# Start-up loads of a two-layer decoder: rope query and key weights first on two queues, the context weights last, and their splitting moved behind the context units

## Chip, cores and metric

The kernel runs on the 8 cores of one Trainium2 chip, each with two of the sixteen batch elements and its own copy of the same program; no core waits for another. The metric is the device time in microseconds (us) of the slowest core. Lower is better.

## What is computed

A decoder of two layers on `x` of 16 x 256 x 128, with a context `ctx_1024` of 16 x 1601 x 128, in float32:

```python
x = _layernorm(x + _L0_attn_ref(x, ...))            # 16 heads of 8, rotary embedding on q and k
x = _layernorm(x + _L0_xattn_ref(x, ctx_1024, ...)) # 16 heads of 64 over 1601 context rows
x = _layernorm(x + _L0_ffn_ref(x, ...))
x = _layernorm(x + _L1_attn_ref(x, ...))            # 16 heads of 8
x = _layernorm(x + _L1_xattn_ref(x, ctx_1024, ctx_1024, ...))  # 16 heads of 8 over the context
x = _layernorm(x + _L1_ffn_ref(x, ...))             # 8 experts, one for each row
```

The part that matters here is the first line and the preparation of the second:

```python
q = (x @ Wq + bq); k = (x @ Wk + bk); v = (x @ Wv + bv)
o1 = x1 * c - x2 * s        # apply_rope on q and on k, pairs of columns
o2 = x1 * s + x2 * c
out = softmax(q @ k.T / sqrt(8)) @ v
# for the second line, independent of x:
k = context @ Wk            # 128 x 1024
v = context @ Wv            # 128 x 1024
```

## The kernel before

The program is a row of stages written by hand for five engines: rope attention, 64-dimension ("wide") attention, chunked attention, cross attention, experts. Each of the first four is `attention8` or `wide_attention`, a block in which every engine has its own list of instructions and waits on semaphores.

**Units.** The work around the attention proper is cut into units, tuples such as `("X",)`, `("Q", 0)`, `("K", 3)`. Each engine walks the same list of units and does its part of each: `pe_unit`, `act_unit`, `dve_unit`, `pool_unit`. A unit's product goes from the tensor engine (PE) through one of three shared banks (5, 6, 7) that a planner hands out in turn in the order of the list. For the rope stage, X turns `x` of one batch element (transposes, L598); ScalarE (ACT) copies it out (L631); `("Q", g)` and `("K", g)` multiply it by the weights and by the weights with swapped pairs (L601); VectorE (DVE) adds the biases and multiplies by cosine and sine (L689, L691) into a slot of its own for Q and one for K, and waits for `op_ready` before it overwrites a slot (L687 and L688); GpSimd (POOL) adds the two halves and splits the sum into a high and a low part (L650 to L662). SyncE (SP) then spreads the queries with four small DMAs a group (L577). `("V",)` is the values (L605, L725).

**Units beside.** In the rope stage the keys and values of the wide stage are made from the context in between. Their units: `("W",)` splits the two 128 x 1024 weights `wk` and `wv` into a half-precision high part (ACT, L288) and a low part (DVE, L309) and has no part on PE and no bank; `("C", i)` turns 512 context rows (PE L262, ACT L293, DVE L314); `("K", p, i, b)` and `("V", half, t, b)` multiply the split weights with the turned context (PE L271 and L280) and are taken out by ACT (L299, L303) and DVE (L323). PE's part of a V or K waits until both low parts are made. 20 per cent of them go into the prologue of the stage, mixed with the rope units of the first batch element by `mixed` (L93); the rest go between the attention steps. The list is `made` in `decoder` (L1992 to L1994), and `W` is its first.

**Order of the loads.** SP issues, in this order: `x` of batch element 0, the identity, the half-precision identity (both on the semaphore `constants_loaded`), then in `made.load` thirteen rope operands on one semaphore (bq, bk, lo, bv, wq, wqs, wk, wks, cos, sin, bqs, bks, wv), then wo and bo, then `x` of batch element 1 (L869 to L877, L566). ACT issues, before its first computation, the wide stage's `wk` and `wv` (512 KB each) and then the context (12 x 128 rows, then 65 rows; L241 to L247). PE's first X waits for `x` and both identities; its first Q waits for all thirteen operands:

```python
        if u == ("Q", 0) and b < 0:
            pe.wait_ge(w_ld, weights)
```

ACT and SP take their DMAs in program order, and an engine that issues a DMA does nothing else until it is issued. `prologue` (L815) lists the units of the first batch element with the first fifth of the units beside, X first or W first, as `mixed` puts them.

The functions that the change touches, with the line numbers of the profile:

## Time and profile before

| | |
|---|---|
| time, median of 3 runs (lowest to highest) | 897.89 us (896.22 to 898.01) |
| the profiled execution | 895.91 us |
| its span on the slowest core (core 5) | 894.1 us |
| spans of the other cores | 889.2 to 893.5 us |
| busy over the span | PE 745.6, DVE 650.8, ACT 546.4, POOL 410.3 us |
| mean granted clock of PE, core 5 | 0.932 |
| moved over the span | 15.14 MB |

The span is from the first to the last instruction of a core; 1.8 us of the execution lie around it. The page divides the span in 40 slices of 22.35 us. Busy times of the engines overlap and don't add up to the span; what counts for a change is which wait ends last at the place that it touches. A DMA has two times: when its engine issued it, and when it landed. In the rows, L12 is a line of the kernel before, PEld is a weight load of PE, and an engine's name with a q (ACTq, SPq) is its sequencer, which issues DMAs. `room` and `wide_whole` are large buffers: the rope operands and their products lie in `room`, the context and the wide weights in `wide_whole`.

### The profile page before, as it was taken

Reading aid. Unit: us, or ns where it says so; the run is one execution under the profiler, and the core shown is the slowest. Engines: PE = TensorE matmul, PEld = TensorE weight load, DVE = VectorE, ACT = ScalarE, POOL = GpSimd, SP = SyncE. Lnnn points to the kernel's source line nnn. Section 1 sums busy time; section 2 is a strip of 40 time slices with the busy share of each in tenths; the row PEclk is TensorE's granted clock in tenths of the full one; section 3 lists DMA queues with packets and bytes.
Section 4 is the critical chain, followed back from the end, with each engine's and each line's share of the span. In section 5 each row is a group of like instructions: output and inputs, shape, how many; then the busy total and the mean of one; then the engine's idle time right before and its main releaser. Section 6 shows DMA issues by size and latency. Waiting matters only on the chain. (4 is left out here: it accounts for less than half of the span.)

```text
span 894.1 us, 16134 instructions; the slowest of 8 cores (889.2 to 894.1 us)
## 1 busy us (share of the span) xinstructions
PE 745.6 (83%) x5660; PEld 359.6 (40%) x5660; DVE 650.8 (73%) x1348; ACT 546.4 (61%) x1030; POOL 410.3 (46%) x353
## 2 busy tenths in 40 slices
PE   2677875898889999999979955795899999999795
PEld 1333321344444555655535642442233333332342
DVE  2666867788887888788885847886887888981344
ACT  1244663377777788778758401491277777677594
POOL 4712430466666666566667724542012236200363
PEclk9989996899999999999999985897599999999798
DMA  6010002000000000000000001100010001100000
GB/s 176 13 40 5 30 1 72 1 1 1 1 1 1 1 1 1 1 1 1 1 1 1 15 1 36 26 2 12 1 33 28 28 28 60 37 1 1 1 1 12
DMA packets 17518, 15.14 MB, mean 17 GB/s; under 512 B 4596, under 2 KB 13558, under 8 KB 17438
## 3 DMA queue, kind: packets, MB, share of 16 engines
q1 hardware_dynamic: 14800, 11.65, 4.7%
q10 hardware_dynamic: 2638, 2.46, 1.1%
q8 instruction: 45, 0.74, 0.4%
q14 instruction: 35, 0.29, 0.1%
HBM read 12.27 MB, written 0.26 MB: 14 GB/s over the span
## 5 line engine op out<-in xcount | busy, mean ns | idle before, releaser
L1546 POOL TENSOR_TENSOR wide_acc<-wide_acc,exps 128x512 f32<-128x512 f32 (+1 forms) x164 | 209.4, 1277 | 91.8 <-ACT exps L1480 79.9
L1023 ACT ACTIVATE exps<-banks 128x512 f32<-128x512 f32 (+1 forms) x272 | 154.0, 599 | 115.7 <-PE banks L935 113.7
L1578 DVE TENSOR_REDUCE wide_mpart<-banks 128x1 f32<-128x400 f32 (+1 forms) x256 | 138.7, 572 | 48.5 <-PE banks L1356 36.6
L1480 ACT ACTIVATE exps<-banks 128x512 f32<-128x512 f32 (+1 forms) x208 | 122.2, 597 | 71.5 <-PE banks L1378 61.8
L1112 DVE TENSOR_REDUCE cross_mpart<-banks 128x1 f32<-128x400 f32 (+1 forms) x256 | 132.3, 569 | 31.3 <-PE banks L912 27.7
L1390 PE MATMUL banks<-exps,values 128*64 128x256 f32 (+1 forms) x832 | 111.3, 392 | 0.0
L1356 PE MATMUL banks<-keys,wide_Q 128*128 128x400 f16 (+1 forms) x256 | 85.6, 356 | 28.5 <-DVE wide_mpart L1578 20.8
L1377 PE MATMUL banks<-wide_Q,keys 128*128 128x256 f16 (+1 forms) x416 | 103.6, 276 | 3.5 <-ACT exps L1480 1.8
L1378 PE MATMUL banks<-wide_Q,wide_whole 128*128 128x256 f16 (+1 forms) x416 | 103.4, 276 | 0.0
L912 PE MATMUL banks<-keys,queries_apart 128*128 128x400 f16 (+1 forms) x256 | 84.6, 365 | 12.9 <-PEq L865 8.7
L935 PE MATMUL banks<-queries_apart,keys 128*128 128x512 f16 (+1 forms) x208 | 79.8, 391 | 5.8 <-DVEq L1136 2.8
L479 POOL TENSOR_TENSOR keys<-cross_raw,cross_hi 128x512 f16<-128x512 f32 (+1 forms) x32 | 30.2, 946 | 118.1 <-ACT cross_hi L472 117.7
L323 DVE TENSOR_TENSOR keys<-banks,keys 64x512 f16<-64x512 f32 (+1 forms) x128 | 73.5, 574 | 13.5 <-ACTq L300 9.9
L299 ACT ACTIVATE keys<-banks 64x512 f16<-64x512 f32 (+1 forms) x128 | 63.9, 499 | 26.5 <-PE banks L271 25.0
L1498 ACT ACTIVATE wide_whole<-keys 64x512 f16<-64x512 f16 (+1 forms) x128 | 68.7, 537 | 6.8 <-PEq L865 4.1
L948 PE MATMUL banks<-exps,values 128*32 128x256 f32 (+1 forms) x832 | 67.6, 397 | 0.0
L1390 PEld LDWEIGHTS banks<-exps,values 128*64 128x64 f32 (+1 forms) x832 | 51.4, 136 | 36.6 <-issue 19.1
L1356 PEld LDWEIGHTS banks<-keys,wide_Q 128*128 128x128 f16 x256 | 23.7, 98 | 82.6 <-DVE wide_mpart L1578 56.7
L280 PE MATMUL banks<-wide_wv_parts,contextT 128*128 128x512 f16 (+1 forms) x156 | 44.2, 395 | 10.2 <-DVEq L1148 3.3
L1377 PEld LDWEIGHTS banks<-wide_Q,keys 128*128 128x128 f16 (+1 forms) x416 | 41.4, 100 | 25.4 <-ACT exps L1480 6.9
L912 PEld LDWEIGHTS banks<-keys,queries_apart 128*128 128x128 f16 x256 | 22.9, 99 | 71.0 <-DVE cross_mpart L1112 48.8
L1378 PEld LDWEIGHTS banks<-wide_Q,wide_whole 128*128 128x128 f16 (+1 forms) x416 | 41.6, 100 | 15.7 <-issue 0.5
(231 smaller groups left out, 1164.5 us busy)
## 6 DMA issues: line engine op xcount, KB each, us to landing
moe_whole<-in_moe_w SPq DMA_DIRECT2D x16, 256.0 KB, 3.0
wide_whole<-in_ctx ACTq DMA_DIRECT2D x1, 768.0 KB
wide_whole<-in_ctx SPq DMA_DIRECT2D x1, 768.0 KB
wide_whole<-in_wide_wk ACTq DMA_DIRECT2D x1, 512.0 KB, 6.6
wide_whole<-in_wide_wv ACTq DMA_DIRECT2D x1, 512.0 KB, 8.8
queries_apart<-room SPq DMA_DIRECT2D x32, 16.0 KB, 1.8
room<-in_wide_wq SPq DMA_DIRECT2D x1, 512.0 KB, 3.6
wide_wo<-in_wide_wo SPq DMA_DIRECT2D x1, 512.0 KB, 3.4
```

Source lines behind the costliest of these rows:

```text
L323: nc.vector.tensor_tensor(K1[o, u[1] % 4, i, a:z], M(b, u)[r, 0:z - a], K1[r, u[1] % 4, i, a:z], ALU.subtract)
L912: last = nc.tensor.matmul(out[:, 0:z - a], QZ[:, par, 4 * g + j, t * 128:t * 128 + 128], KO[:, par, g, a:z], start=True, stop=True, skip_g ...
L935: nc.tensor.matmul(psB[0:kn[kt], i], KO[:, par, g, kt * 128:kt * 128 + kn[kt]], QZ[:, par, 4 * g + 2 * i:4 * g + 2 * i + 2, :], start=True ...
L1023: nc.scalar.activation(P[0:kn[kt], (g * STEPS + s) % 8].rearrange("p j q -> p (j q)"), psB[0:kn[kt], s % 2], ACT.Exp, scale=SCALE).then_in ...
L1112: nc.vector.tensor_reduce(mpart[:, t, j, part:part + 1], k.ps[:, score_banks[ch % AB], 0:cuts[part + 1] - cuts[part]], AX.X, ALU.max).then ...
L1356: nc.tensor.matmul(k.ps[:, SCORE_BANKS[ch % AB], 0:z - a], Q1[:, p % 4, i, t * 128:t * 128 + 128], K1[:, p % 4, i, a:z], start=True, stop= ...
L1377: nc.tensor.matmul(out, K1[:, p % 4, i, ks], Q1[:, p % 4, i, :], start=True, stop=False, skip_group_check=True)
L1378: last = nc.tensor.matmul(out, K2[:, p % 2, i, ks], Q2[:, p % 4, i, :], start=False, stop=True, skip_group_check=True)
L1390: last = nc.tensor.matmul(psO[i * DQ:(i + 1) * DQ, 0:S], V[0:kn[t], t, (2 * p + i) * DQ:(2 * p + i + 1) * DQ], P[0:kn[t], (p * KT + t) % 8 ...
L1480: nc.scalar.activation(P[0:kn[t], (p * KT + t) % 8].rearrange("k i q -> k (i q)"), psB[0:kn[t], (p * KT + t) % 2], ACT.Exp, scale=SCALE).t ...
L1546: nc.gpsimd.tensor_tensor(out[0:kn[t]], out[0:kn[t]], exps_of(p, t)[0:kn[t]], ALU.add).then_inc(p_summed, 1)
L1578: nc.vector.tensor_reduce(mpart[:, t, 1 - i, part:part + 1], k.ps[:, SCORE_BANKS[ch % AB], 0:cuts[part + 1] - cuts[part]], AX.X, ALU.max). ...
```

## The change

Four edits.

1. The rope operands have three semaphores in place of one: wq, wqs, bq, bqs, cos, sin and lo count as query loads, wk, wks, bk and bks as key loads, and only bv and wv stay on the old one. Within each of the two groups the widest comes first.
2. The query loads follow the identity on SP's queue, ahead of the half-precision identity, which gets a semaphore of its own (waited for by the first transpose of the maxima). The key loads are the first four DMAs that ACT issues.
3. ACT then issues the context, and the wide stage's `wk` and `wv` last (they were first).
4. `W` stands behind the four units C in the list, and the prologue keeps X ahead of all (`own[:1]`), so that W comes behind C3 instead of ahead of X. PE's first C waits for the identity too, since X no longer vouches for it.

```diff
@@ wide_context: pe_unit
         if u[0] == "C":
             if u[1] == 0:
                 pe.wait_ge(c_ld, (b + 2) * 32)
+                if b < 0:
+                    pe.wait_ge(k.const_ld, 16)
@@ attention8_operands
+    q_w_ld, k_w_ld = (sem("query_weights_loaded"), sem("key_weights_loaded")) if rope else (None, None)
+    q_loads, k_loads = [], []
...
-        loads.append((t, src))
+        first = {"wq": q_loads, "wqs": q_loads, "bq": q_loads, "bqs": q_loads, "cos": q_loads, "sin": q_loads, "lo": q_loads,
+                 "wk": k_loads, "wks": k_loads, "bk": k_loads, "bks": k_loads} if rope else {}
+        first.get(name, loads).append((t, src))
...
+    def load_first(eng, which, at):
+        for t, src in which:
+            eng.dma_start(t, src).then_inc(at, 16)
+
+    def load_queries(eng):
+        load_first(eng, sorted(q_loads, key=lambda x: -x[1].shape[-1]), q_w_ld)
+
+    def load_keys(eng):
+        load_first(eng, sorted(k_loads, key=lambda x: -x[1].shape[-1]), k_w_ld)
...
         if u == ("Q", 0) and b < 0:
+            if rope:
+                pe.wait_ge(q_w_ld, 16 * len(q_loads))
+            else:
+                pe.wait_ge(w_ld, weights)
+        if rope and u == ("K", 0) and b < 0:
+            pe.wait_ge(k_w_ld, 16 * len(k_loads))
+        if rope and u[0] == "V" and b < 0:
             pe.wait_ge(w_ld, weights)
         if u[0] == "X":
             if rope:
                 pe.wait_ge(k.x_ld[b + 1], 16)
-                pe.wait_ge(k.const_ld, 32)
+                pe.wait_ge(k.const_ld, 16)
...
+        if rope and u == ("Q", 0) and b < 0:
+            pool.wait_ge(q_w_ld, 16 * len(q_loads))
         pool.wait_ge(raw_ready, raw_no(b, u) + 1)
...
-        if u in (("Q", 0), ("K", 0)) and b < 0 or u == ("V",):
+        if rope and u == ("Q", 0) and b < 0:
+            dve.wait_ge(q_w_ld, 16 * len(q_loads))
+        elif rope and u == ("K", 0) and b < 0:
+            dve.wait_ge(k_w_ld, 16 * len(k_loads))
+        elif u in (("Q", 0), ("K", 0)) and b < 0 or u == ("V",):
             dve.wait_ge(w_ld, weights)
@@ attention8
-    prologue = mixed([] if prologue_made else [u for s in setups for u in s if u not in made_before], besides[0])
+    own = [] if prologue_made else [u for s in setups for u in s if u not in made_before]
+    prologue = own[:1] + mixed(own[1:], besides[0])
@@ the sync engine
                     sp.dma_start(k.ident[:], k.ident_src).then_inc(k.const_ld, 16)
-                    sp.dma_start(k.ident16[:], k.ident16_src).then_inc(k.const_ld, 16)
+                    made.load_queries(sp)
+                    sp.dma_start(k.ident16[:], k.ident16_src).then_inc(k.const16_ld, 16)
@@ max_rows
                     pe.wait_ge(mx_ready, G + 1)
+                    if rope and G == 0:
+                        pe.wait_ge(k.const16_ld, 16)
@@ the scalar engine, ahead of its first unit
+                if rope:
+                    made.load_keys(act)
@@ decoder
             def load_context(act):
+                context.load(act, 0)
                 context.load_weights(act)
-                context.load(act, 0)
...
-            made = [(-1, u) for u in [("W",)] + turned + made]
+            made = [(-1, u) for u in turned + [("W",)] + made]
```

What this moves, as the two programs' instructions stand on the engines. On ACT, from its first instruction to the first value taken out; `room<-banks` is the copy of X, `contextT` the units C, `wide_wk_parts` and `wide_wv_parts` the two high parts of W. Before:

```order
L241 DMA wide_whole<-in_wide_wk 128x1024
L242 DMA wide_whole<-in_wide_wv 128x1024
L246 DMA wide_whole<-in_ctx 128x12x128
L247 DMA wide_whole<-in_ctx 65x128
L288 ACT_TABLE_LOAD
L288 ACTIVATE wide_wk_parts<-wide_whole 128x1024
L288 ACTIVATE wide_wv_parts<-wide_whole 128x1024
L631 ACTIVATE room<-banks 128x256
L293 ACTIVATE contextT<-banks 128x512 x3
L293 ACTIVATE contextT<-banks 128x65
L303 ACTIVATE values<-banks 128x512
```

With the change:

```order
L577 DMA room<-in_rope_wk 128x512
L577 DMA room<-in_rope_wks 128x512
L577 DMA rope_bk<-in_rope_bk 128x4
L577 DMA rope_bks<-in_rope_bks 128x4
L247 DMA wide_whole<-in_ctx 128x12x128
L248 DMA wide_whole<-in_ctx 65x128
L242 DMA wide_whole<-in_wide_wk 128x1024
L243 DMA wide_whole<-in_wide_wv 128x1024
L655 ACT_TABLE_LOAD
L655 ACTIVATE room<-banks 128x256
L296 ACTIVATE contextT<-banks 128x512 x3
L296 ACTIVATE contextT<-banks 128x65
```

ACT issues eight DMAs in place of four; the context's two come fifth and sixth in place of third and fourth, with smaller loads ahead of them, and the two ACTIVATEs of W leave the head of the list for the place right behind the last C.

On DVE, from the last memset of the start to the first wide key; `rope_bq` and `rope_bk` mark the rope units Q and K (two rows each), `contextT` the units C, `wide_wk_parts` and `wide_wv_parts` the two low parts of W. Before:

```order
L1171 MEMSET room 128x64
L309 TENSOR_TENSOR wide_wk_parts<-wide_whole,wide_wk_parts 128x1024
L309 TENSOR_TENSOR wide_wv_parts<-wide_whole,wide_wv_parts 128x1024
L314 TENSOR_TENSOR contextT<-banks,contextT 128x512
...
L314 TENSOR_TENSOR contextT<-banks,contextT 128x65
L689 SCALAR_TENSOR_TENSOR room<-banks,rope_bk,room 128x256
L691 SCALAR_TENSOR_TENSOR room<-banks,rope_bks,room 128x256
L725 TENSOR_TENSOR room<-banks,rope_bv 128x32x8
L323 TENSOR_TENSOR keys<-banks,keys 64x512 x2
```

With the change:

```order
L1208 MEMSET room 128x64
L317 TENSOR_TENSOR contextT<-banks,contextT 128x512
...
L317 TENSOR_TENSOR contextT<-banks,contextT 128x65
L719 SCALAR_TENSOR_TENSOR room<-banks,rope_bk,room 128x256
L721 SCALAR_TENSOR_TENSOR room<-banks,rope_bks,room 128x256
L312 TENSOR_TENSOR wide_wk_parts<-wide_whole,wide_wk_parts 128x1024
L312 TENSOR_TENSOR wide_wv_parts<-wide_whole,wide_wv_parts 128x1024
L755 TENSOR_TENSOR room<-banks,rope_bv 128x32x8
L326 TENSOR_TENSOR keys<-banks,keys 64x512 x2
```

The two low parts go from the head of the list to between the unit K1 and the rope values. On PE one pair of neighbours is exchanged behind K1 (the rope values' two matmuls now come ahead of the first wide value's three), POOL's list is as before, and SP's is the order told above.

## Rows read from the trace of the kernel before

**Rows 1.** The page: PE and the DMA engines in 40 slices of the span.

```profile
PE   2677875898889999999979955795899999999795
...
DMA  6010002000000000000000001100010001100000
```

**Rows 2.** Timeline, PE: X, first C, first Q (start, us, engine, line).

```profile
10.91 0.66 PE L598 MATMUL banks<-identity,x 128*128 128x128 f32 x2 [10.91 <-DMA identity<-in_ident]
...
15.46 1.11 PE L262 MATMUL banks<-identity,wide_whole 128*128 128x128 f32 x4 [3.89 <-DMA wide_whole<-in_ctx]
...
19.62 2.05 PE L601 MATMUL banks<-room 128*128 128x256 f32 x4 [3.04 <-DMA rope_wv<-in_rope_wv]
```

**Rows 3.** Timeline: W on ACT and DVE, the first to start 11.01.

```profile
11.01 1.04 ACT L288 ACTIVATE wide_wv_parts<-wide_whole 128x1024 f16<-128x1024 f32 x1
11.13 1.23 DVE L309 TENSOR_TENSOR wide_wk_parts<-wide_whole,wide_wk_parts 128x1024 f16<-128x1024 f32 x1 [7.72 <-ACT wide_wk_parts L288]
...
12.28 1.22 DVE L309 TENSOR_TENSOR wide_wv_parts<-wide_whole,wide_wv_parts 128x1024 f16<-128x1024 f32 x1
```

**Rows 4.** Timeline: first wide value, K1 on DVE, first wide key on PE.

```profile
27.27 0.81 PE L280 MATMUL banks<-wide_wv_parts,contextT 128*128 128x512 f16 x3
...
27.80 0.48 DVE L689 SCALAR_TENSOR_TENSOR room<-banks,rope_bk,room 128x256 f32<-128x256 f32 x1 [0.33 <-POOLq L674]
...
28.12 0.60 ACT L303 ACTIVATE values<-banks 128x512 f32<-128x512 f32 x1 [2.11 <-PE banks L280]
28.20 0.48 DVE L691 SCALAR_TENSOR_TENSOR room<-banks,rope_bks,room 128x256 f32<-128x256 f32 x1
...
28.73 0.82 PE L271 MATMUL banks<-contextT,wide_wk_parts 128*128 128x512 f16 x3 [0.20 <-ACT values L303]
```

**Rows 5.** Timeline: DVE's first wide key and Q2, POOL's Q2, the first exponential.

```profile
30.91 1.40 DVE L323 TENSOR_TENSOR keys<-banks,keys 64x512 f16<-64x512 f32 x2 [1.61 <-ACTq L300]
...
32.50 0.48 DVE L689 SCALAR_TENSOR_TENSOR room<-banks,rope_bq,room 128x256 f32<-128x256 f32 x1 [0.19 <-issue]
...
33.50 0.73 POOL L650 TENSOR_TENSOR room<-room 128x256 f32<-128x256 f32 x1 [0.80 <-DVEq L693]
...
46.21 0.60 ACT L1023 ACTIVATE exps<-banks 128x512 f32<-128x512 f32 x1 [9.21 <-PE banks L935]
```

**Rows 6.** DMA queues, 2 to 7 us (packets, MB, share); q1 is SP's, q10 ACT's.

```profile
DMA packets 499, 0.94 MB, mean 189 GB/s; under 512 B 29, under 2 KB 303, under 8 KB 499
...
q10 hardware_dynamic: 211, 0.80, 63.2%
q1 hardware_dynamic: 288, 0.14, 15.0%
```

**Rows 7.** DMA queues, 7 to 11 us.

```profile
q10 hardware_dynamic: 1273, 0.85, 79.7%
q1 hardware_dynamic: 706, 0.16, 22.1%
```

**Rows 8.** DMA queues, 11 to 15 us.

```profile
DMA packets 1258, 1.29 MB, mean 322 GB/s; under 512 B 214, under 2 KB 842, under 8 KB 1258
...
q1 hardware_dynamic: 827, 1.08, 77.4%
q10 hardware_dynamic: 431, 0.21, 22.8%
```

**Rows 9.** Timeline of the issues: the longest on ACT; SP's ninth and tenth.

```profile
2.16 3.49 ACTq L247 DMA_DIRECT2D wide_whole<-in_ctx  x1
...
6.63 1.16 SPq L566 DMA_DIRECT2D room<-in_rope_wqs  x1
...
7.83 1.99 SPq L566 DMA_DIRECT2D room<-in_rope_wk  x1
```

**Rows 10.** DMA issues of the first 30 us: KB, us from issue to landing.

```profile
room<-in_rope_wqs SPq DMA_DIRECT2D x1, 256.0 KB, 7.5
```

**Rows 11.** Window of 2 us: PE, PEld, DVE, ACT, POOL busy, then granted clock.

```profile
42.00:44.00 2.00, 0.21 (x3) 0.13 (x2) 1.50 (x4) 0.00 (x0) 1.27 (x2) 0.50 0.14 34
```

More of the change, by code:

```diff
@@ L159, in core_buffers @@
     k.free = [c.enter_context(nc.semaphore(f"bank_free{i}")) for i in range(len(SHARED_BANKS))]
+    k.const16_ld = c.enter_context(nc.semaphore("identity16_loaded"))
     k.const_ld = c.enter_context(nc.semaphore("constants_loaded"))
@@ L735, in attention8_operands @@
     made.pe, made.act, made.dve, made.pool = pe_unit, act_unit, dve_unit, pool_unit
+    made.load_queries, made.load_keys = load_queries, load_keys
     made.load, made.spread, made.groups, made.scores_wait = load, spread_queries, len(q_ld), scores_wait
```

## Prediction, on record before the changed kernel was run

> **What bounds the kernel at the place of the change.** I read the page of the profile first. PE's first slice of 22 us is the emptiest of its 40 (2 tenths), while the DMA engines are at 6 tenths in it and nearly idle later [rows 1]. So the start is bound by loading. Next, the timeline of that slice: PE does three things in the first 20 us and waits for a load ahead of each, 10.9 us for the identities, 3.9 for the context, 3.0 for the last of the thirteen rope operands. The first C runs from 15.46 to 16.57, the first Q (Q0) starts at 19.62 [rows 2]. From Q0 on nothing waits for a load of the start; it is a chain PE, DVE, POOL. K1 on DVE starts at 27.80, released by POOL (the slot of K0), and ends at 28.68; the first wide key starts on PE at 28.73, as soon as DVE has emptied the bank [rows 4]; DVE takes its low part out from 30.91 and only then does Q2, at 32.50; POOL has been idle for 0.80 us when Q2's product reaches it at 33.50; the first exponential is at 46.21 [rows 5]. All later loads are issued behind waits, so nothing downstream hangs on absolute time: what Q0 gains, less what is added between Q0 and 46.21, should reach the end in full.
>
> **What the DMA engines moved.** Up to 15 us, when the context had about landed, ACT's queue moved 0.80 + 0.85 + 0.21 = 1.86 MB in 1,915 packets, SP's 0.14 + 0.16 + 1.08 = 1.38 MB in 1,821 [rows 6 to 8]. The first 5 us run at 189 GB/s, the last 4 at 322 [rows 6, 8].
>
> **The change, part by part.**
>
> *Semaphores and order of the loads.* Q0 no longer waits for wv, bv and the keys. It still stands behind the first C on PE, so it starts 1.11 us after the context has landed, or when the query loads have, whichever is later. If the context landed no sooner, Q0 would start at about 16.6 in place of 19.62: **3.0 us earlier**.
>
> *When the context lands.* Ahead of it on ACT's queue lay 1.05 MB (two weights of 512 KB); now 0.52 MB of rope keys and 4 KB of biases. SP's queue now brings 0.79 MB of query loads ahead of the small ones. If SP's queue moves as many packets beside it as before, these are, in its new order, x, identity, all query loads, half-precision identity, bv, wv, wo and most of bo, some 1.26 MB instead of 1.38. Together 1.35 (keys and context) + 1.26 = 2.6 MB in place of 3.24. The 0.6 MB saved are worth 1.9 us at 322 GB/s and 2.4 at 250, the mean of 3.24 MB over 13 us. Against it stand 256 more packets of 16 bytes; with 1,979 packets in the 4 us of small ones [rows 7] they cost about 0.5. **The context lands 1.8 us earlier**, at 13.6 instead of 15.4. Bounds: nothing, if turns and not bytes set the pace; 2.8 us if the 0.52 MB are saved at the 189 GB/s of the first stretch [rows 6].
>
> *Whether the query loads are there.* The last is SP's ninth DMA. The ninth before, wqs, was issued at 6.63 and took 7.5 us to land, 14.1, with 0.87 MB up to it; now it is 0.96 MB up to the ninth, but 0.5 MB less on the other queue [rows 9, 10]. So about 13 to 14, at or under the 14.7 of the context plus its unit C. Q0 starts at **14.8**, 4.8 us earlier; however early the context is, it won't start before about 13.
>
> A rule of the Trainium skill (DMA: Bandwidth & Descriptors, section Issuing engines are not separate DMA queues) speaks against half of this edit: DMAs started by several engines run on the same 16 DMA engines, and it only saves issue time. The trace agrees: the shares of the two queues add up to about 100% [rows 8]. By that rule the keys on ACT's queue win nothing and lie ahead of the context; the sum above counts them there already.
>
> *The half-precision identity* leaves X's wait. X starts earlier than 10.9, but X isn't what Q0 waits for. Nothing.
>
> *W behind C3 and K1.* On ACT its two conversions of 1.04 us each fell in time that waited for loads [rows 3]; now they stand behind the last C, where ACT was idle for 2.11 us [rows 4]: hidden, if the weights have landed. On DVE the low parts took 1.23 and 1.22 us, from 11.13 to 13.50, that is 2.4 us, in idle time [rows 3]. Now they stand behind K1 on DVE. PE's first wide value waits for both, and the first wide key follows it on PE: three matmuls that take 0.81 us with their fill, 0.65 of it from one start to the next, as I estimate [rows 4]. Before, the key started 0.05 us after K1's end; now 0.1 + 2.4 + 0.65 = 3.15 after it. What is queued behind: the key's product, its low part on DVE, and behind that in DVE's order Q2, on which POOL, idle for 0.80 us already, waits [rows 5]. So it lies on the path in full: **3.1 us lost**. Nothing of it can be taken up by POOL, which only gets idler.
>
> *The wide weights last.* They need to have landed, with 1.04 and 1.22 us of work on the second, before DVE is through K1 and the first low part. K1 ends 4.8 us earlier than 28.68, at 23.9; both low parts end at 26.3; so `wv` may land until 23.9. The bytes of the start are the same, and before, the last load waited for had landed at 19.62 [rows 2]. Cover of some 4 us: nothing.
>
> *ACT's four more issues.* ACT issued its fourth DMA for 3.49 us, to 5.65, and SP's tenth took 1.99 with many outstanding [rows 9]. Four more at 0.45 and two stalls of 2 us put ACT's last issue at about 11.5 and the table load (1.28 us) at 13; X's copy is needed at 14.7. Nothing, with 1.5 us of cover.
>
> *PE's clock.* PE now idles for some 2.5 us between the rope values and the first wide value. Before, it idled for 3.9 us ahead of the first C, and that C's four transposes took 1.11 us [rows 2]; from 42 to 44 us, where it was busy for only 0.21 of 2 us, its granted clock was 0.50, the lower of the two levels, 1.2 of 2.4 GHz [rows 11]. At it the two units' 0.81 and 0.82 us could double. Bounds: 0 and 1.6 us; I take 0, since PE is idle for less time here than in either row.
>
> Sum: 3.0 + 1.8 - 3.1 = **1.7 us faster**. It is made on core 5 of the profiled execution, whose time of 895.91 us (a span of 894.1 and 1.8 around it) is 2.0 under the median of the three runs. Taken from the profiled time it gives 894.2, from the median, which I forecast, 897.89 - 1.7 = **896.2**.
>
> **Rivals.**
>
> *A. Turns, not bytes.* If the two queues share the engines packet by packet and this sets the pace, up to the context's end ACT's queue has 2,113 rows to bring instead of 1,857 (256 of weights and 1,601 of context, now with 256 of biases). For it: up to 15 us the queues moved 1,915 and 1,821 packets, nearly equal. Against: 100 packets a microsecond in the first stretch, 495 in the second, 315 in the third [rows 6 to 8], so wide packets do cost more. At the mean of both queues, 3,736 packets in 13 us, the 256 cost 0.9 us. The context then lands as before or up to 0.9 us later, and the 3.0 won and the 3.1 lost cancel: 898.0, at most 898.9. The Trainium skill (DMA: Bandwidth & Descriptors, section Queues, rings and completion order) states such turns, a packet of one queue and then the next.
>
> *B. ACT is held at its last issues (slower).* The two 512 KB loads now stand behind 1,600 packets of the context, and ACT can't copy X out before it has issued them. For it: long issues occur on both queues where much is outstanding [rows 9]. Against: ACT's fourth issue ended at 5.65, when the context had hardly begun to move. If the issues waited until the context is through at 13.6, with up to 2 us for each, ACT would load its table at about 17 and copy X by 18.6. Q0 at 18.6 is 1.0 early, less 3.1: 2.1 slower, 900.0. It decides from a copy of X later than 18.3.
>
> *C. The full lead comes through.* If the 3.1 us of W were taken up somewhere (in the stretch to 46.21, where DVE and POOL have gaps), 4.8 remain: 893.1. Against: the chain from K1 over the wide key to Q2 has no gap.
>
> **How the numbers follow.** About 0.2%, 1.8 us, is what a measurement of this kernel can tell from no change. Forecast (1 to 3.5 us faster: from a context 1.1 us early to a Q0 at 13) 0.60, of which 0.40 lie above 1.8 (1.7 of the 2.5 us of that stretch do); A 0.22; B 0.11; C 0.05; something not named and slower 0.02. Faster 0.40 + 0.05 = 0.45; same 0.20 + 0.22 = 0.42; slower 0.13. The range reaches from C's 893.1 to just short of B, 899.6, and holds A and the bounds of the clock; 0.13 is left out above and little below.
>
> **What would show it.** Right: PE's first C at about 13.6 and Q0 at 14.8 (core 5), released by the context's unit, not by a load; DVE's low parts right behind K1 at about 24; the wide key about 3.1 us behind K1's end; the first exponential near 44.4. Wrong: a first C at 15 or later (A); ACT's table load behind 15 us (B); the low parts released by ACT or by a load, or Q2 following K1 at the old distance of 3.8 us (C).

## The result, and the profile after

The changed kernel takes **900.18 us** (median of 6 runs, 899.15 to 900.98); the kernel before, in 6 runs beside it, 895.88. The ratio is 1.0044, with a 95% interval of 1.0028 to 1.0059: **slower by 4.3 us** where 1.7 us faster was forecast, and outside the range. A pair taken later gave 1.0052 [1.0036, 1.0068]. In some executions, whatever the kernel, the cores of one die show a lower granted clock and the time is 2 to 8% longer; times, ratios and mean spans in this document leave these executions out.

The page of the slowest core (core 2; below the rows of [rows 1] again). PE's first slice is as empty as it was:

```profile
span 898.2 us, 16136 instructions; the slowest of 8 cores (896.2 to 898.2 us)
...
PE   2567876798889999999979964795899999999795
...
DMA  6010102000000000000000001100010002100000
```

The rest is read on core 5, on which the prediction was made. PE's first 40 us, from its timeline (start, us, what, idle time before it and what ended it), and SP's issue of the load that it waits for at 18.08; to set beside [rows 2, 4]:

```profile
7.17 0.66 PE L622 MATMUL banks<-identity,x 128*128 128x128 f32 x2 [7.17 <-DMA identity<-in_ident]
16.70 1.12 PE L265 MATMUL banks<-identity,wide_whole 128*128 128x128 f32 x4 [8.87 <-DMA wide_whole<-in_ctx]
18.08 2.05 PE L625 MATMUL banks<-room 128*128 128x256 f32 x4 [0.27 <-DMA rope_lo<-in_rope_lo]
...
21.43 0.60 PE L265 MATMUL banks<-identity,wide_whole 128*128 128x128 f32 x4
...
24.87 0.63 PE L629 MATMUL banks<-rope_wv,room 128*128 128x128 f32 x4
30.68 1.44 PE L283 MATMUL banks<-wide_wv_parts,contextT 128*128 128x512 f16 x3 [5.18 <-DVE wide_wv_parts L312]
31.91 1.49 PE L274 MATMUL banks<-contextT,wide_wk_parts 128*128 128x512 f16 x3
33.19 1.43 PE L625 MATMUL banks<-room 128*128 128x256 f32 x4
34.46 0.81 PE L283 MATMUL banks<-wide_wv_parts,contextT 128*128 128x512 f16 x3
```

```profile
7.99 1.50 SPq L577 DMA_DIRECT2D rope_lo<-in_rope_lo  x1
```

The first C starts at 16.70, which is 1.2 us later than before and not 1.8 earlier. Q0 starts at 18.08, 1.5 us earlier and not 4.8, and a load ends its wait: `lo`, of 1 KB. The same load ends it on all eight cores, after 0.27 to 1.73 us. Then PE idles for 5.18 us, and the first value takes 1.44 us where the one at 34.46 takes 0.81.

The same stretch on DVE and POOL, from their timelines (against [rows 3, 5]):

```profile
26.74 0.47 DVE L721 SCALAR_TENSOR_TENSOR room<-banks,rope_bks,room 128x256 f32<-128x256 f32 x1
27.36 1.57 DVE L312 TENSOR_TENSOR wide_wk_parts<-wide_whole,wide_wk_parts 128x1024 f16<-128x1024 f32 x1
28.85 1.69 DVE L312 TENSOR_TENSOR wide_wv_parts<-wide_whole,wide_wv_parts 128x1024 f16<-128x1024 f32 x1
...
34.76 1.40 DVE L326 TENSOR_TENSOR keys<-banks,keys 64x512 f16<-64x512 f32 x2 [3.89 <-ACTq L303]
36.34 0.48 DVE L719 SCALAR_TENSOR_TENSOR room<-banks,rope_bq,room 128x256 f32<-128x256 f32 x1 [0.19 <-issue]
```

```profile
27.23 0.61 POOL L679 TENSOR_TENSOR room<-room,rope_lo 128x256 f16<-128x256 f32 x1
27.99 1.47 POOL L688 TENSOR_TENSOR room<-room 128x256 f16<-128x256 f32 x1
29.73 1.38 POOL L676 TENSOR_TENSOR room<-room 128x256 f32<-128x256 f32 x1 [0.28 <-issue]
...
37.35 0.73 POOL L676 TENSOR_TENSOR room<-room 128x256 f32<-128x256 f32 x1 [4.66 <-DVEq L723]
38.22 0.61 POOL L679 TENSOR_TENSOR room<-room,rope_lo 128x256 f16<-128x256 f32 x1
38.97 0.67 POOL L688 TENSOR_TENSOR room<-room 128x256 f16<-128x256 f32 x1
```

The low parts took 1.23 and 1.22 us in [rows 3]. They now take 1.57 and 1.69, and POOL's operations beside them 1.47 and 1.38 us, about twice what the same lines take at 37.35 and 38.97.

PE's granted clock in windows of 2 us (us, busy time of PE, PEld, DVE, ACT, POOL, then the clock, the DMA share and GB/s):

```profile
26.00:28.00 2.00, 0.00 (x0) 0.00 (x0) 1.52 (x3) 0.00 (x0) 1.54 (x4) 1.00 0.07 16
28.00:30.00 2.00, 0.00 (x0) 0.00 (x0) 2.00 (x2) 0.00 (x0) 1.72 (x2) 1.00 0.00 0
30.00:32.00 2.00, 1.32 (x4) 0.53 (x5) 0.87 (x2) 0.00 (x0) 1.73 (x2) 0.65 0.09 22
32.00:34.00 2.00, 2.00 (x6) 1.22 (x5) 0.00 (x0) 1.16 (x2) 0.67 (x1) 0.50 0.05 11
```

After 5.18 us without a matmul the clock is at its lower level, 1.2 of 2.4 GHz, when the first value comes: from 30.68 to 31.90 alone the granted clock is 0.50. From 34.46 to 35.20 it is 1.00 again.

What the DMA queues moved from 2 to 7, 7 to 11 and 11 to 15 us (packets, MB, share; q10 is ACT's, q1 SP's), against [rows 6 to 8]:

```profile
q10 hardware_dynamic: 461, 0.52, 48.7%
q1 hardware_dynamic: 532, 0.42, 34.3%
```

```profile
q10 hardware_dynamic: 1325, 0.67, 59.2%
q1 hardware_dynamic: 562, 0.54, 42.7%
```

```profile
q10 hardware_dynamic: 580, 0.93, 73.3%
q1 hardware_dynamic: 429, 0.11, 15.4%
```

Up to 11 us both queues together moved 2.15 MB (1.95 before), but ACT's only 1.19 (1.65 before) and SP's 0.96 (0.30 before): SP's wide query loads, which were issued behind small ones before, now run beside the context from the start. ACT's queue had 0.5 MB less ahead of the context and lost 0.46 MB to the other queue. And from 11 to 15 us it moved 0.93 MB in 580 packets, 1.6 KB each: most of these bytes are rows of the wide weights (4 KB) and not of the context (512 bytes). By 15 us it had moved 2.12 MB; keys and context are 1.35 of them, so 0.77 MB of the two weights had passed, and the context was not whole before 16.70. They did not wait behind it. Up to 15 us both queues together moved 3.19 MB, almost the 3.24 of before: the 0.6 MB that the prediction saved went to these weights.

What the DMA issues took from issue to landing (KB, us), of all issues up to 30 us:

```profile
wide_whole<-in_wide_wk ACTq DMA_DIRECT2D x1, 512.0 KB, 8.1
wide_whole<-in_wide_wv ACTq DMA_DIRECT2D x1, 512.0 KB, 11.2
...
rope_lo<-in_rope_lo SPq DMA_DIRECT2D x1, 1.0 KB, 10.0
```

**Where the 4.3 us are.** Four times, each as the mean of the eight cores: Q0 starts, K1 ends on DVE, the first wide key starts, the first exponential starts.

| | before | after | stretch grew by |
|---|---|---|---|
| first C | 14.66 | 15.83 | |
| Q0 | 19.05 | 17.84 | -1.2 |
| K1 ends | 28.10 | 26.96 | +0.1 |
| first wide key | 28.16 | 31.66 | +4.6 |
| first exponential | 45.40 | 49.70 | +0.8 |

The sum is +4.3 at the first exponential, which is the whole difference in time. On core 5 the 4.70 us from K1's end (27.21) to the key (31.91) are 0.15 to the first low part, 3.18 for both, 0.14 to the value and 1.23 from the value's start to the key's.

### The profile page after: what moved, and what is told of

It reads as the page before. It is cut to its first block and busy times, and to the rows that moved or that the text cites. A ratio compares the mean times of both kernels' runs of the same rounds, so it can differ in the third digit from the quotient of the medians.

```text
span 898.2 us, 16136 instructions; the slowest of 8 cores (896.2 to 898.2 us)
## 1 busy us (share of the span) xinstructions
PE 749.5 (83%) x5660; PEld 361.5 (40%) x5660; DVE 649.1 (72%) x1348; ACT 546.2 (61%) x1030; POOL 412.0 (46%) x353
```

## The experiments

All times of a table row are means of the eight cores of one execution, us; the ratio is to the kernel before, run beside it. Single cores lie apart: the first C between 12.68 and 16.20 in the kernel before. In rope_first and w_behind_c0 the columns compare less directly, for there units change places ahead of them.

| kernel | first C | Q0 | K1 ends | wide key | first exp. | ratio [95%] |
|---|---|---|---|---|---|---|
| before | 14.66 | 19.05 | 28.10 | 28.16 | 45.40 | |
| changed | 15.83 | 17.84 | 26.96 | 31.66 | 49.70 | 1.0044 [1.0028, 1.0059] |
| w_late_only | 14.44 | 18.70 | 27.76 | 32.40 | 50.39 | 1.0069 [1.0056, 1.0082] |
| loads_only | 19.38 | 20.29 | 29.28 | 29.34 | 46.72 | 1.0013 [1.0004, 1.0023] |
| w_behind_c0 | 16.32 | 17.81 | 28.70 | 29.41 | 46.74 | 1.0025 [1.0014, 1.0035] |
| small_first | 14.85 | 19.05 | 28.17 | 32.87 | 50.86 | 1.0069 [1.0057, 1.0081] |
| ctx_first | 10.58 | 17.86 | 26.99 | 31.67 | 49.68 | 1.0069 [1.0052, 1.0086] |
| keys_on_sp | 16.25 | 17.16 | 26.16 | 26.22 | 43.56 | 0.9987 [0.9975, 0.9999] |
| rope_first | 21.26 | 12.03 | 22.91 | 31.58 | 47.24 | 1.0006 [0.9995, 1.0016] |
| gap_filled | 16.02 | 17.78 | 26.87 | 30.98 | 48.28 | 1.0048 [1.0036, 1.0061] |
| sem_only | 13.93 | 18.00 | 27.13 | 27.18 | 44.56 | 0.9991 [0.9975, 1.0007] |
| small_ahead | 13.56 | 15.61 | 24.74 | 24.80 | 42.10 | 0.9972 [0.9950, 0.9994] |
| changed_again | 15.90 | 17.64 | 26.74 | 31.42 | 49.47 | 1.0052 [1.0036, 1.0068] |
| gap_filled_2 | 15.82 | 17.84 | 26.94 | 31.20 | 48.60 | 1.0050 [1.0028, 1.0073] |

**The change in its two halves.** W behind the context units, in the kernel before, and nothing else:

```diff
-    prologue = mixed([] if prologue_made else [...], besides[0])
+    own = [] if prologue_made else [...]
+    prologue = own[:1] + mixed(own[1:], besides[0])
...
-            made = [(-1, u) for u in [("W",)] + turned + made]
+            made = [(-1, u) for u in turned + [("W",)] + made]
```

> The kernel before with one edit: the weight-splitting unit W behind C3 (and X ahead of all), all loads as before. Theory W (its place is the loss): with Q0 unmoved at 18 to 20.4 us, the two low parts run on DVE behind K1 beside POOL's work, 1.6 to 1.7 us each in place of 1.22, PE's first wide key starts 4.7 us behind K1's end and in the low clock, the first exponential comes about 5 us later (near 50.5 on the mean of the cores): 4.5 to 5.5 us slower than before. Rival L (the new order of the loads is the loss): within 1 us of before.

It took 902.25 us against 896.02, and the stretch from K1's end to the wide key is 4.64 us, as in the changed kernel. This half alone costs 6.2 us in time (5.0 at the first exponential). The other half, semaphores and loads of the change with W and the weights' load back at the head:

```diff
-    prologue = own[:1] + mixed(own[1:], besides[0])
+    prologue = mixed(own, besides[0])
...
+                context.load_weights(act)
                 context.load(act, 0)
-                context.load_weights(act)
...
-            made = [(-1, u) for u in turned + [("W",)] + made]
+            made = [(-1, u) for u in [("W",)] + turned + made]
```

> The changed kernel with W back at the head of the list and the wide weights back ahead of the context on ACT's queue, behind the rope keys; the query and key loads with their own semaphores stay. Theory W: the first wide key again 0.05 us behind K1's end; the context lands later than before by the 0.5 MB of rope keys ahead of it (16 to 17.5 us), Q0 right behind it at 17.3 to 18.7, so 0 to 1.5 us faster than before. Rival L: 3 us or more slower.

897.37 us against 896.02: slower than before by 1.3 us, where 0 to 1.5 us faster was expected. The rope keys on ACT's queue and the wide queries on SP's, all ahead of the context, bring the first C from 14.66 to 19.38, later than the 16 to 17.5 expected. So neither half wins anything by itself, and the two are not additive: with W late, the weights may be loaded behind the context, which gives back 3.55 us of the first C and 2.45 of Q0.

**W at a cheaper place.** The changed kernel with W right behind the first context unit:

```diff
-            made = [(-1, u) for u in turned + [("W",)] + made]
+            made = [(-1, u) for u in turned[:1] + [("W",)] + turned[1:] + made]
```

> The changed kernel with W behind C0 in place of C3; on DVE its low parts then stand behind Q0, before POOL has much to do. Theory W: the low parts take 1.22 us each where POOL is idle (up to 1.7 where it isn't) and delay K0 by 1 to 2 us, the first wide key starts within 0.5 us of K1's end, no low clock there: 2.5 to 4 us faster than the changed kernel, at or up to 1 us under before. Rival L: as the changed kernel, 4 us slower than before. It falls if the wide weights, which landed at 18 to 19.2, hold it.

The first exponential is 3.0 us earlier than in the changed kernel (46.74), the time 898.04, 2.0 us over before, where at or under it was expected. At this place W still costs: from Q0 to K1's end 10.89 us against 9.05 before, and from there to the wide key 0.71 against 0.06. Its DVE and POOL on core 5 show one low part with POOL idle at its start, and one beside POOL:

```profile
20.89 1.23 DVE L312 TENSOR_TENSOR wide_wk_parts<-wide_whole,wide_wk_parts 128x1024 f16<-128x1024 f32 x1
20.95 1.75 POOL L676 TENSOR_TENSOR room<-room 128x256 f32<-128x256 f32 x1 [11.32 <-DVEq L723]
22.03 1.75 DVE L312 TENSOR_TENSOR wide_wv_parts<-wide_whole,wide_wv_parts 128x1024 f16<-128x1024 f32 x1
22.84 1.41 POOL L679 TENSOR_TENSOR room<-room,rope_lo 128x256 f16<-128x256 f32 x1
```

DVE, which started first, took its 1.23; POOL's operation, 0.06 us later, took 1.75 and ended 0.58 us after DVE's; then DVE, second in line, took 1.75. The rows read as if whoever comes second waits for the other. The Trainium skill (SBUF — State Buffer, section Who interferes with whom) says that a VectorE instruction with two SBUF inputs contends with a GpSimd one that reads SBUF, and that issue order decides who blocks; these rows agree.

**The clock.** Matmuls without a use in PE's gap, ahead of its wait for the low parts:

```diff
                 if b < 0:
+                    if t == 0:
+                        for _ in range(22):
+                            nc.tensor.matmul(k.ps[:, WEIGHED_BANK], k.cT[:, 0, 0, 0:128], k.cT[:, 0, 0, 0:512], ...)
                     pe.wait_ge(wl_ready, 2)
```

> The changed kernel, and in PE's idle time behind the rope values 22 matmuls of 128x512 whose product nobody reads (into the bank of the weighed values, from the turned context), ahead of the wait for the low weights. If PE's idle 5.2 us lowered the clock of the first wide value and key, these two take 0.81 us again in place of 1.44 and 1.49, the key starts 4.0 us behind K1's end in place of 4.7, and the first exponential comes about 1.3 us earlier than in the changed kernel; DVE's two low parts stay at 1.57 and 1.68. 3 us slower than before. If the idle time isn't the cause, nothing moves.

> The changed kernel itself, unaltered, on the chip of this call, as the partner of the next run. Expected: ratio 1.004 to 1.007, Q0 at 17.8, first exponential at 49.7, the three matmuls of the first wide value at the lower clock (1.4 us where 0.8 is usual).

> The changed kernel with 22 matmuls of 512 columns on data at hand, into a bank that nothing reads, put on TensorE ahead of the first wide value's wait, so that its clock should not fall in the gap of 5.2 us that W leaves there (they leave the result as it is). The theory that the fallen clock costs 1.2 to 1.4 us: first wide value and key at 0.8 us each, first exponential 1.2 to 1.4 us before that of the changed kernel, time 0.8 to 1.4 us under it. Rival (the clock's loss is in the shadow of VectorE): both times within 0.5 us of each other.

On core 5 of the first:

```profile
25.53 4.91 PE L283 MATMUL banks<-contextT 128*128 128x512 f16 x22
30.57 0.82 PE L287 MATMUL banks<-wide_wv_parts,contextT 128*128 128x512 f16 x3
31.22 0.81 PE L274 MATMUL banks<-contextT,wide_wk_parts 128*128 128x512 f16 x3
```

The value takes 0.82 us, and the stretch from K1's end to the first exponential is 21.41 and 21.66 us in the two runs, against 22.74 and 22.73 in the changed kernel: 1.1 to 1.3 us, as the clock's theory has it. The mean span of the eight cores (median over the runs) is 895.4 and 895.9 against 896.3 and 896.3. But the time, that of the slowest core, is 900.02 and 900.61 against 900.18 and 900.51, where 0.8 to 1.4 us less was expected. So the clock's cost is shown at the first exponential, its worth in the kernel's time is not: between the two theories this test is undecided.

**What Q0 waits for.** The query loads with the smallest first, in the changed kernel:

```diff
-        load_first(eng, sorted(q_loads, key=lambda x: -x[1].shape[-1]), q_w_ld)
+        load_first(eng, sorted(q_loads, key=lambda x: x[1].shape[-1]), q_w_ld)
```

> The changed kernel with the query loads in the opposite order, the three of 16 or 8 bytes a partition first and the two of 256 KB last. In the changed kernel Q0 waited 0.3 to 1.7 us for the last small one, landed 10 to 11.5 us after its issue. If these waits come from small loads standing behind wide ones on a slow DMA engine, wqs is last now with the same bytes ahead and lands no earlier, within 0.5 us; if small loads are slow in themselves, Q0 follows C0 at once and the time falls by 0.3 to 1.5 us. Either way W's loss stays: 3 to 4.5 us slower than before.

The context is 1 us earlier, but now wqs is last and Q0 waits 3.86 us for it (core 5). On the mean Q0 starts at 19.05, 1.2 us later than in the changed kernel and not within the 0.5 us expected; the first exponential is 1.2 us later too. Then ACT's queue with the context ahead of the keys:

```diff
-                if rope:
-                    made.load_keys(act)
...
-                    beside.before_act(act)
+                    beside.before_act(act, made.load_keys)
...
-            def load_context(act):
+            def load_context(act, keys):
                 context.load(act, 0)
+                keys(act)
                 context.load_weights(act)
```

> The changed kernel with the context as ACT's first DMAs, ahead of the rope keys. If the bytes ahead of it on its queue set its landing, the first C starts 2 us earlier than in the changed kernel, near 13.8 on the mean of the cores. If the slowest DMA engine with both queues' rows sets it, it moves by under 1 us. Q0 is then held by the last of the query loads, at 17.5 to 18.5, as in the changed kernel: the time stays within 1 us of the changed kernel, 3.5 to 5 us slower than before.

The context has no trouble here: the first C is at 10.58, 5.2 us earlier. Q0 stays at 17.86 and the first exponential at 49.68; the time is 901.66 us. PE on core 5:

```profile
12.39 1.12 PE L265 MATMUL banks<-identity,wide_whole 128*128 128x128 f32 x4 [1.35 <-DMA wide_whole<-in_ctx]
18.92 2.05 PE L625 MATMUL banks<-room 128*128 128x256 f32 x4 [5.41 <-DMA rope_lo<-in_rope_lo]
```

So the query loads are a second limit at about 17.8, right behind the first, and this change of order on ACT's queue doesn't move Q0. With all query and key loads spread over both queues, ahead of the context, the rope units ahead of the context's, and W behind C1:

```diff
-        load_first(eng, sorted(q_loads, ...), q_w_ld)
+        load_first(eng, sorted(q_loads, ...)[0::2], q_w_ld)
+        load_first(eng, sorted(k_loads, ...)[0::2], k_w_ld)
-        load_first(eng, sorted(k_loads, ...), k_w_ld)
+        load_first(eng, sorted(q_loads, ...)[1::2], q_w_ld)
+        load_first(eng, sorted(k_loads, ...)[1::2], k_w_ld)
...
-    prologue = own[:1] + mixed(own[1:], besides[0])
+    first = 5 if rope else 1
+    prologue = own[:first] + mixed(own[first:], besides[0])
...
-            made = [(-1, u) for u in turned + [("W",)] + made]
+            made = [(-1, u) for u in turned[:2] + [("W",)] + turned[2:] + made]
```

> Both queues bring the rope operands first (wq, cos, bq, lo, wk, bk on SP; wqs, sin, bqs, wks, bks on ACT), the context and the wide weights behind; the units Q0, K0, Q1, K1 stand ahead of the first C, and W behind C1. Q0 waits for no context: 1.3 MB are ahead of it in place of 2.6, so it starts at 9 to 12 us. POOL's chain of eight units of 2.6 us could then end 7 us earlier than before, but the wide units wait for the context at 15 to 18 and for the wide weights at 18 to 20, and Q2 stands behind W on DVE: first exponential 2 to 5 us earlier than before, 2 to 5 us faster. If the low parts beside POOL and a low clock behind PE's idle time eat it, within 1 us of before.

Q0 starts at 12.03, 7 us before that of the kernel before, and it is all lost. The next rope unit, K0, waits for the 2 KB `bk` on every core, for 0.49 to 4.09 us; the first C, at 21.26, stands behind four rope units on PE and follows them without a wait for the context on any core. The first wide key is at 31.58 as in the changed kernel, two low parts of 1.23 and 1.64 us ahead of it again. 896.19 us against 895.59: no difference that can be told, where 2 to 5 us faster was expected.

**No rope load on ACT's queue.** loads_only, with the keys on SP behind the queries:

```diff
+                    made.load_keys(sp)
...
-                if rope:
-                    made.load_keys(act)
```

> The three semaphores alone, nearly: ACT loads as before (wide weights, context), W at the head as before; SP brings queries, then keys, then the rest. In the version with the keys on ACT and the weights ahead of the context, the first C slipped from 14.7 to 19.4 and Q0 followed at once. Here 0.5 MB less lie ahead of it: the context lands at 15 to 17 and Q0 starts at 16.5 to 18.5, with W free again: Q0 1 to 2 us earlier than before, time 0 to 2 us under before. If the query loads' wide rows hold the context back as much as the keys did, Q0 is at 19 or later and the time at or above before.

894.78 us against 895.59, ratio 0.9987 [0.9975, 0.9999]: just faster than before. Without 0.5 MB of keys ahead of it the context is 3.1 us earlier than in loads_only, Q0 follows it at once, no load ends Q0's wait.

**The finer waits alone.** All loads in the order of before, and only the three semaphores and that of the half-precision identity (against the kernel before; the waits are those of the change):

```diff
-        loads.append((t, src))
+        which = first.get(name, loads)
...
+        in_order.append((t, src, which))
...
-        for t, src in loads:
-            sp.dma_start(t, src).then_inc(w_ld, 16)
+        for t, src, which in in_order:
+            sp.dma_start(t, src).then_inc(q_w_ld if which is q_loads else k_w_ld if which is k_loads else w_ld, 16)
```

> Only the finer waits of the change: every load, its queue and its order as before, W and the wide weights where they were before; the query loads, the key loads and the half-precision identity each have their own semaphore. What is tested is the term of 3.0 us that the prediction gave to the finer waits. By that term the first C stays at 14.7 us (mean of cores) and Q0 starts right behind it, or when the last query bias of the old order has landed, at 16.0 to 17.0 in place of 19.05: first exponential 2 to 3 us earlier (42.4 to 43.4), time 2 to 3 us under before, ratio 0.997. Rival (the last loads all land together, so that a semaphore of fewer loads gains little): Q0 at 18 or later, ratio 0.999 to 1.000.

Q0 is at 18.00, 1.05 us earlier; it now waits for `bqs`, of 2 KB, on all eight cores. The first C is 0.7 us earlier too, though no load was moved: so much two executions can differ by, and part of the 1.05 may be no more than that. Core 5:

```profile
14.42 1.12 PE L265 MATMUL banks<-identity,wide_whole 128*128 128x128 f32 x4 [4.00 <-DMA wide_whole<-in_ctx]
18.25 2.04 PE L627 MATMUL banks<-room 128*128 128x256 f32 x4 [2.71 <-DMA rope_bqs<-in_rope_bqs]
```

SP issued `bqs` at 12.04 and it took 6.1 us to land, behind 1.3 MB of wide loads. This is what the rival expected, Q0 at 18 or later and a ratio of 0.999 to 1.000; the 3.0 us of the prediction are not there.

This kernel and keys_on_sp differ in the order of SP's loads alone; what ACT issues, and W's place, are the same. With the wide query and key weights moved forward on SP the first C goes from 13.93 to 16.25: **the other queue's order alone puts the context 2.3 us later.** ACT's queue from 7 to 11 us, here (keys_on_sp is shown below: 0.56 MB, 47.7%):

```profile
q10 hardware_dynamic: 1319, 0.79, 67.4%
```

**The small loads ahead of the wide ones**, in keys_on_sp:

```diff
-        load_first(eng, sorted(q_loads, key=lambda x: -x[1].shape[-1]), q_w_ld)
+        for which, at in ((q_loads, q_w_ld), (k_loads, k_w_ld)):
+            load_first(eng, [x for x in which if x[1].shape[-1] < 8], at)
+        for which, at in ((q_loads, q_w_ld), (k_loads, k_w_ld)):
+            load_first(eng, sorted([x for x in which if x[1].shape[-1] >= 8], key=lambda x: -x[1].shape[-1]), at)
...
-                    made.load_keys(sp)
```

The wide stage's weights are loaded ahead of the context, as in the kernel before and in keys_on_sp, and not behind it as the next text says:

> All rope loads on SP with nothing of them on ScalarE's queue, and the five small ones (lo and four biases) ahead of the wide weights; W at its old place ahead of the context units, load of wide weights behind the context. What is tested: that a small load issued behind wide ones lands late because it has to wait at the slowest DMA engine. If so, with the small loads ahead Q0 no longer waits for lo and starts 1.1 us behind the context or at the last wide query load, at 16.0 to 17.2, first exponential 42.5 to 43.6, ratio 0.996 to 0.999. Rival (the wide loads themselves are the last): Q0 at 17 to 19 with the wait at wqs, cos or sin, ratio 0.999 to 1.001.

```profile
13.60 1.12 PE L265 MATMUL banks<-identity,wide_whole 128*128 128x128 f32 x4 [3.24 <-DMA wide_whole<-in_ctx]
15.61 2.05 PE L628 MATMUL banks<-room 128*128 128x256 f32 x4 [0.89 <-DMA room<-in_rope_sin]
```

Q0 is at 15.61, 3.4 us before that of before, and W costs nothing at its old place. 893.35 us against 895.40, ratio 0.9972 [0.9950, 0.9994]: **the version that beats both**. The first C came at 13.56, 2.7 us earlier than in keys_on_sp, though only the order of SP's loads differs. Here are the packets of ACT's queue and of SP's from 7 to 11 us, first of keys_on_sp, then of small_ahead:

```profile
q1 hardware_dynamic: 493, 0.66, 49.0%
q10 hardware_dynamic: 712, 0.56, 47.7%
```

```profile
q10 hardware_dynamic: 1451, 0.85, 71.3%
q1 hardware_dynamic: 827, 0.21, 29.6%
```

SP's small packets leave ACT's queue 71% of the engines, wide ones leave it 48%; by 11 us it has moved 1.77 MB here (0.92 up to 7 us) and 1.39 there. In keys_on_sp no load held Q0 behind the context, so what is won here is the earlier context: the five small loads seem to act as a delay of the wide ones in its favour.

## Why the prediction was wrong, by its own steps

Forecast and result are 6.0 us apart. On the mean of the cores 3.6 of them lie at Q0 (1.2 us earlier in place of 4.8), 1.5 between K1 and the wide key (4.6 in place of 3.1), 0.8 between the key and the first exponential, where nothing was put, and 0.1 between Q0 and K1.

- **"When the context lands" failed.** It lands 1.2 us later, not 1.8 earlier (mean of the cores: 15.82 to 16.32 in the five executions with the changed kernel's loads, 13.93 to 14.66 in the three with the loads of before). The step gave SP's queue as many packets as before and so 1.26 MB by the context's end; but 0.96 MB came by 11 us, where 0.30 MB were before, and they took from the context what the missing weights had freed. It also took the weights to stand behind the context because they are issued behind it: 0.77 MB of them had passed by 15 us, at 4 KB a row against 512 bytes. Bytes were saved ahead of the context in the order of issue, not in the order of moving. That SP's order delays the context is shown by sem_only beside keys_on_sp (2.3 us); what the weights that passed it cost was not measured alone. Rival A (turns, the context as before or up to 0.9 later) came nearest for the context; its size, 0.9, is under 1.2, and its picture of a packet of one queue and then one of the other is not what the rows show: 1,325 packets against 562 from 7 to 11 us.
- **"Whether the query loads are there" failed too.** 13 to 14 us was taken from how long wqs had taken; the ninth load is now `lo`, and it lands at 18.0 after 10.0 us. The 3.0 us "if the context landed no sooner" rested on this as well: sem_only shows 1.05 at most, since the last of the small query loads lands at 18.1 there. In ctx_first, with the context 5.2 us earlier, Q0 doesn't move.
- **"W behind C3 and K1": right mechanism, wrong size.** It lies on the path in full, but costs 4.6 us up to the key, not 3.1, and 0.8 more up to the first exponential. Of the difference 0.8 is DVE and POOL in each other's way (3.18 for both low parts against 2.37 in [rows 3]); "POOL, which only gets idler" overlooked that POOL is busy with the rope units' products just then. Another 0.6 is the first value at the lower clock: 1.23 us from its start to the key's, where 0.65 was estimated.
- **"PE's clock" was taken at its lower bound of 0** for an idle time of 2.5 us; it was 5.18, which is more than the 3.9 us that the argument leaned on. The 1.11 us of the first C, given as a row for this term, were no sign that an idle time is cheap: the same four transposes take 0.60 at 21.43. What slowed that first C stays open, since the granted clock reads 1.00 there. The 2.5 counted little but the low parts; from the end of PE's rope values (25.50) to K1's end lie another 1.7 us, and the low parts take 3.2. The clock costs 1.1 to 1.3 us up to the first exponential, within the bounds of 0 and 1.6: the 0.6 up to the key and the 0.8 behind it that are named above, or most of them.
- **"ACT's four more issues" held:** the last ended at 9.90, the table load started at 9.93, both earlier than estimated. Rival B, with almost the time that was measured, fell: right sum, wrong mechanism. Rival C fell as well. "The wide weights last" held on the path: DVE waited for nothing between K1 and the low parts.
- **The start's lead reaching the end in full held**, with its sign turned: +4.3 at the first exponential, +4.3 in time. Over the other kernels the two agree within about 2 us.

The chance of a slower kernel was put at 0.13, all but 0.02 of it on one mechanism. A wait of 3.1 us that was certain stood against gains of 4.8 that hung on when loads would land; that should have carried more.

**Open:** why the slowest core's time does not follow when the clock's 1.1 to 1.3 us are given back; why ctx_first has a ratio of 1.0069 at the first exponential of the changed kernel (1.0044 and 1.0052); and that small loads land late because of what stands ahead of them on the same engines is inferred from their landing times and from small_ahead, since no view here shows the single DMA engine.

## What to carry to other kernels

When a unit is moved off an idle stretch at the start, price it at its new place with its neighbours: who else is busy there, how long another engine will stand still, and who is behind it. W was free where it stood, for everybody was waiting for loads. And treat issue order on two queues as a share and not as a sequence: what a consumer waits for is the last of its loads to land, and what the other queue puts on the engines meanwhile moves that. Small loads first is no rule by itself: ahead of all wide ones, with no rope load on ACT's queue, they were part of the fastest version here; in the changed kernel the same order of the query loads made Q0 1.2 us later, since a wide one was then last.

## What the runs showed of the hardware

- A load of 1 KB, issued at 7.99 us behind 0.99 MB of SP's loads, took 10.0 us to land, longer than a 256 KB load issued before it (6.8 us). The Trainium skill (DMA: Bandwidth & Descriptors, section Why a DMA increments its semaphore by 16 and not by 1) says that a transfer runs on up to 16 DMA engines that finish independently, and is done with the last of them; no view here shows this, but the landing times fit.
- The order of loads on SP's queue alone moved the landing of what ACT's queue brings: the first C at 13.93 with SP's loads in the old order (sem_only), at 16.25 with the wide query and key weights moved forward (keys_on_sp).
- DVE's subtraction of two SBUF tensors of 128x1024 took 1.22 us alone, and 1.57 to 1.75 beside POOL; POOL's operations of 0.61 to 0.73 took 1.38 to 1.75.
- After 5.18 us without a matmul three products of 512 columns took 1.44 us, at a granted clock of 0.50; with the gap filled 0.82.
